# Attention with values and residual kept in SBUF, maxima turned two batches ahead, and their split on Pool

### What is the reference?

```python
B, S, D = 16, 128, 128; H, DH = 16, 8          # F = 512, 8 experts and a shared one
x = x + diffusion(x)                             # laplacians, per-batch factors
x = x + experts(x)                               # silu(x Wg) * (x Wu) Wd, gated, plus the shared one
x = x + lora(x) + lang_embed                     # by the batch's language
q = (side + b_self) @ Wq + bq                    # side = fside_BxSxS_0
k = concat([x + b_prev, side + b_self]) @ Wk + bk
v = concat([x, side]) @ Wv + bv
score_prev = einsum('bhqd,bhkd->bhqk', q, k[:, :, :l1]) * SCALE   # keys at and behind seq_len masked
score_self = (q * k[:, :, l1:]).sum(-1, keepdims=True) * SCALE
w = softmax(concat([score_prev, score_self], -1))
attn = einsum('bhqk,bhkd->bhqd', w[..., :-1], v[:, :, :l1]) + w[..., -1:] * v[:, :, l1:]
return x + attn @ Wo + bo
```

### Which lines change?

Values of the keys, own values and the residual stay in SBUF (`keys_values`, `own_values`, `x3`, the last in the place of `x1`); their DRAM tensors, stores and loads go, and the output is stored from `x3`. The DRAM rows of queries and keys are laid out by pair of batches, so that a partition's four groups of 256 tokens are contiguous; the stores are two for each one of before. The blocks' inner axes change places accordingly. SyncE's loop over pairs is unrolled, with constant addresses. The mask of the keys leaves the scores by key and becomes a bias of the exponential (`mask_col`, picked by Pool); the ones beside the values are set once. The maxima of batches 0 and 1 are turned in the last expert slots, later ones two batches ahead. All four weighings of a batch go to the next body, with eight tiles of probabilities in place of four, and its normalisation and output product follow there and one body later. In the loop VectorE only merges the maxima with the own score; Pool takes the three other steps as four operations, two multiplications by -1, the remainder, and the argument of the own exponential.

```diff
...
+EARLY_TURN = {31: 0, 33: 1}
+EARLY_COPY = {32: 0, 34: 1}
...
-        v_prev_d, v_self_d = v_d[:, :, 0:H * VW], v_d[:, :, H * VW:]
-        x3_d = dram("x3_d", (B, S, D))
 
 
         squares = sb("squares", [128, 2, 128])
...
         x1 = sb("x1", [128, NT, TB, S])
+        x3 = x1
+
+
+        with ExitStack() as values:
+            keys_values = values.enter_context(nc.sbuf_tensor("keys_values", [128, NT, N], F32))
+            own_values = values.enter_context(nc.sbuf_tensor("own_values", [128, NT + 2, N], F32))
...
+            def store_rows(dst, t, places):
+
                 his, lo = places
-                for s in his:
-                    sp.dma_start(of_place[:, s, :, tok], rows_hi[:].bitcast(F32)).then_inc(rows_stored, 16)
-                sp.dma_start(of_place[:, lo, :, tok], rows_lo[:].bitcast(F32)).then_inc(rows_stored, 16)
+                for rows, s in [(rows_hi, s) for s in his] + [(rows_lo, lo)]:
+                    for m in range(TB // PAIR):
+                        to = dst[t * (TB // PAIR) + m].rearrange("(j x) i n -> j x i n", j=GJ)[:, s * DH:(s + 1) * DH]
+                        sp.dma_start(to.rearrange("j r i n -> j (r i) n"),
+                                     rows[:, m * PAIR * S:(m + 1) * PAIR * S].bitcast(F32)).then_inc(rows_stored, 16)
 
             def later_stores(t, side=None):
 
-                n = later_of(t, 0)
-                sp.wait_ge(aux_drained, n + 3)
...
-                sp.wait_ge(aux_drained, n + 5)
-                sp.dma_start(blockwise(x3_d[bass.ds(t * TB, TB)]), x3_stage[:]).then_inc(later_stored, 16)
...
+            def load_blocks(dst, src, p, semaphore):
...
-            load_first(2, 0)
-            later_stores(NT - 1)
-            step(-1, 1, out=False, x3=False)
-            sp.wait_ge(rows_stored, 16 * 3 * 2 * NT)
-            sp.wait_ge(later_stored, 16 * (1 + 2 * NT))
-            with sp.Fori(0, NP // 2 - 2) as g:
-                for m in range(2):
-                    step(g * 2 + m, m)
-            for p in range(NP - 4, NP):
-                step(p, p % 2, first=p + 4 < NP, second=p + 3 < NP, x3=p + 2 < NP)
-            for stored in out_stored:
-                sp.wait_ge(stored, 16 * NP // 2)
+                    sp.dma_start(dst[r, j].bitcast(F32).rearrange("r i n -> r (i n)"),
+                                 src[p, r].rearrange("r i n -> r (i n)")).then_inc(semaphore, 16)
+
+            def load_plain(dst, src, p, semaphore):
+                sp.dma_start(dst[0:ROWS].bitcast(F32).rearrange("r i n -> r (i n)"),
+                             src[p].rearrange("r i n -> r (i n)")).then_inc(semaphore, 16)
+
+            def load_first(p):
+
+                m = p % 2
+                load_blocks(k_blocks[m], k_rows, p, first_loaded[m])
+                sp.dma_start(k_blocks[m][ROWS:ROWS + 1].rearrange("p j i n -> p (j i) n").bitcast(F32),
+                             mask_row[p * PAIR:(p + 1) * PAIR].rearrange("b s -> (b s)").unsqueeze(0).unsqueeze(0)
+                             .to_broadcast([1, H, PAIR * S])).then_inc(first_loaded[m], 16)
+                load_plain(q_plain[m], q_rows, p, first_loaded[m])
+
+            def load_second(p):
+
+                m = p % 2
+                load_blocks(q_blocks[m], q_rows, p, second_loaded[m])
+                load_plain(k_plain[m], k_rows, p, second_loaded[m])
+
+            def store_out(p):
+                sp.wait_ge(out_ready, (p + 1) * PAIR)
+                sp.dma_start(blockwise(out[p * PAIR:(p + 1) * PAIR]),
+                             x3[:].rearrange("p t b s -> p (t b) s")[:, p * PAIR:(p + 1) * PAIR]).then_inc(out_stored, 16)
+
+            def step(p):
+
+                if p + 2 < NP:
+                    sp.wait_ge(s_written, (p + 1) * PAIR * GI)
+                    load_first(p + 2)
+                if 1 <= p < NP - 1:
+                    sp.wait_ge(st_written, p * PAIR * GI)
+                    load_second(p + 1)
+                if p >= 3:
+                    store_out(p - 3)
+
+            sp.wait_ge(mask_stored, 16)
+            sp.wait_ge(rows_stored, ROW_STORES * (2 * NT - 1))
+            for p in range(2):
+                sp.wait_ge(blocks_filled, 2 * (p + 1))
+                load_first(p)
+            for p in range(2):
+                sp.wait_ge(blocks_filled, 2 * (p + 3))
+                load_second(p)
+            for p in range(NP + 3):
+                if p == 2:
+                    later_stores(NT - 1)
+                if p == NP - 4:
+                    sp.wait_ge(rows_stored, ROW_STORES * 2 * NT)
+                step(p)
+            sp.wait_ge(out_stored, 16 * NP)
 
 
 
...
                 for j in range(GJ):
-                    last = mm(pv_ps[n % 2][32 * j:32 * j + 32, i // 2 * S:(i // 2 + 1) * S], v_blocks[n % 2][:, window + 32 * j:window + 32 * j + 32],
-                              probs_t[i][:, j], start=(i % 2 == 0), stop=(i % 2 == 1))
+                    last = mm(pv_ps[32 * j:32 * j + 32, i // 2 * S:(i // 2 + 1) * S],
+                              v_blocks[n % 2][:, window + 32 * j:window + 32 * j + 32],
+                              probs_t[n % 2 * GI + i][:, j], start=(i % 2 == 0), stop=(i % 2 == 1))
                 last.then_inc(pv_written, 1)
...
+
+            def body(b, n, s_next=True):
+
+                for i in range(2):
                     if s_next:
                         scores(b + 2, n + 2, i)
-                    if not first and i < 2:
-                        weigh(b - 1, n - 1, i + 2)
-                    if n >= 2 and i == 0:
-                        project(b - 2, n - 2)
                     scores_t(b, n, i)
-                    if turn_next and i == 0:
-                        turn_max(b + 1, n + 1)
-                    if i >= 2:
-                        weigh(b, n, i - 2)
-                    if not first and i == 2:
-                        turn_pv(b - 1, n - 1)
-                    if not first and i == 3:
-                        turn_attn(b - 1, n - 1)
-                    if isinstance(b, int) and (b, i) in LAST_AUX:
-                        pe.wait_ge(max_copied, b + 2)
-                        later_step(LAST_AUX[b, i], NT - 1)
-
-            pe.wait_ge(max_copied, 1)
-            pe.wait_ge(ones_placed, 32)
-            body(0, 0, first=True)
-            pe.wait_ge(aux_drained, LAST_STEP + 1)
+                last_tile_step(b, 1)
+                if n >= 1:
+                    weigh(b - 1, n - 1, 0)
+                    weigh(b - 1, n - 1, 1)
+                if s_next:
+                    scores(b + 2, n + 2, 2)
+                    scores(b + 2, n + 2, 3)
+                scores_t(b, n, 2)
+                last_tile_step(b, 2)
+                if n >= 1:
+                    weigh(b - 1, n - 1, 2)
+                    weigh(b - 1, n - 1, 3)
+                if n >= 2:
+                    turn_attn(b - 2, n - 2)
+                scores_t(b, n, 3)
+                last_tile_step(b, 3)
+                if n >= 2:
+                    project(b - 2, n - 2)
+                if n >= 1:
+                    turn_pv(b - 1, n - 1)
+                if isinstance(b, int) and b < 2:
+                    pe.wait_ge(aux_drained, LAST_STEP + (1 if b == 0 else 4))
+                if s_next:
+                    turn_max(b + 2, n + 2)
+
+            body(0, 0)
...
             def exp_scores(b, n, i):
-                wait(act, pv_written, (b - 1) * GI + i + 1)
+                if i == 0:
+                    wait(act, pv_written, (b - 1) * GI)
+                    act.wait_ge(mask_picked, b + 1)
                 act.wait_ge(st_written, b * GI + i + 1)
-                activation(probs_t[i][:].rearrange("p j s -> p (j s)"), st_ps[i % 2][:], ACT.Exp).then_inc(exp_done, 1)
+                activation(probs_t[n % 2 * GI + i].rearrange("p j s -> p (j s)"), st_ps[i % 2][:], ACT.Exp,
+                           bias=mask_col[n % 4][:]).then_inc(exp_done, 1)
 
             def place_values(b, n):
 
-                act.wait_ge(v_loaded[n // 2 % 2], loaded(b, n, 1))
-                wait(act, pv_written, (b - 1) * GI)
+                v = keys_values[:].rearrange("p t (b x) -> p (t b) x", b=TB)[:, b]
                 for half in range(HALVES):
                     to = v_blocks[n % 2][:, 2 * half * V_STEP:2 * (half + 1) * V_STEP].rearrange("p (c x) -> p c x", c=HALVES)
-                    activation(to[:, :, 0:128].rearrange("p c (j y) -> p j c y", j=GJ)[:, :, :, 0:VW],
-                               v_prev[n // 2 % 2][:, n % 2, half * H // 2:(half + 1) * H // 2]
-                               .rearrange("p (j c) w -> p j c w", j=GJ), ACT.Identity).then_inc(v_placed, 1)
+                    activation(to[:, :, 0:128].rearrange("p c (j y) -> p j c y", j=GJ)[:, :, :, 0:DH],
+                               v[:, half * D // 2:(half + 1) * D // 2].rearrange("p (j c r) -> p j c r", j=GJ, r=DH),
+                               ACT.Identity).then_inc(v_placed, 1)
 
...
+            def body(b, n, s_next=True):
```

(112 more changed lines are left out.)

218 lines of the change are left out of this document (77 added, 141 removed).

### What does the profiler show before the change?

One profiled execution on the slowest core, in us unless ns is written; L12 is line 12 of the kernel. 1 busy time (PEld: TensorE's weight loads), 2 busy tenths in 40 slices (PEclk: granted clock), 3 DMA queues, 4 the chain that ended last, 5 costly groups with the idle time before them and its releaser, 6 DMA issues.

```text
span 497.1 us, 7804 instructions
## 1 busy us (share of the span) xinstructions
PE 450.9 (91%) x2278; PEld 328.2 (66%) x2278; DVE 344.3 (69%) x634; ACT 267.4 (54%) x544; POOL 191.7 (39%) x187
## 2 busy tenths in 40 slices
PE   6889899789999999999999999999997879978795
PEld 2667678567787887777788776887884434434442
DVE  5398567586777789677778967776875655766562
ACT  2457657465464664546466454646555434545463
POOL 4456676882132533113253311333773121222220
PEclk9689989899999999999999999999999785989889
DMA  5324333220004011000401000032107266455620
GB/s 152 112 79 112 122 86 112 79 67 1 2 7 125 3 63 42 0 0 6 123 2 62 21 1 0 7 104 65 61 22 195 64 176 180 141 168 167 179 74 22
DMA packets 44730, 37.31 MB, mean 75 GB/s; under 512 B 4216, under 2 KB 39196, under 8 KB 44700
## 3 DMA queue, kind: packets, MB, share of 16 engines
q1 hardware_dynamic: 43248, 36.64, 25.4%
q0 software_dynamic: 1024, 0.26, 0.3%
q10 hardware_dynamic: 432, 0.10, 0.1%
HBM read 26.07 MB, written 10.66 MB: 74 GB/s over the span
## 4 chain that ended last, share of the span: by engine, by line
PE 59%; DVE 11%; DMA 8%; SPq 8%; issue 5%; ACT 5%; POOL 3%; ACTq 0%; DVEq 0%
PE acc_ps L550 6%; SPq L460 5%; PE g_ps L550 5%; PE g_ps L552 5%; PE g_ps L551 5%; PE acc_ps L552 5%; PE acc_ps L551 5%; DVE act_lo L1103 4%; DMA w_raw<-in_L_cond_Wu 4%; PE u_ps L550 4%; PE u_ps L552 4%; PE u_ps L551 4%; DVE act_p L1099 3%; PE st_ps L718 3%; PE pv_ps L730 3%
## 5 line engine op out<-in xcount | busy, mean ns | idle before, releaser
L837 ACT ACTIVATE act_p<-g_ps 128x512 f32<-128x512 f32 x144 | 86.1, 598 | 135.4 <-PE g_ps L552 120.2
L1099 DVE TENSOR_TENSOR act_p<-act_p,u_ps 128x512 f32<-128x512 f32 x144 | 98.5, 684 | 72.9 <-PE u_ps L552 45.3
L1103 DVE TENSOR_TENSOR act_lo<-act_p,act_hi 128x512 fp32r<-128x512 f32 x144 | 121.9, 846 | 0.2 <-ACT act_hi L842 0.2
L1305 POOL TENSOR_TENSOR xg_lo<-xg,xg_hi 128x512 fp32r<-128x512 f32 x35 | 50.2, 1433 | 149.4 <-ACT xg_hi L847 149.4
L842 ACT ACTIVATE act_hi<-act_p 128x512 fp32r<-128x512 f32 x144 | 89.8, 624 | 4.8 <-DVE act_p L1099 4.7
L550 PE MATMUL acc_ps<-act_hi,w_split 128*128 128x512 f32 x144 | 62.1, 431 | 15.7 <-DVE act_lo L1103 15.6
L933 ACT ACTIVATE probs_t<-st_ps 128x512 f32<-128x512 f32 x64 | 38.2, 597 | 47.6 <-PE st_ps L718 47.5
L550 PE MATMUL g_ps<-x_hi,w_split 128*128 128x512 f32 (+1 forms) x144 | 58.6, 407 | 1.4 <-DVE x_lo L1128 1.4
L551 PE MATMUL g_ps<-x_lo,w_split 128*128 128x512 f32 (+1 forms) x144 | 57.7, 400 | 0.0
L552 PE MATMUL g_ps<-x_hi,w_split 128*128 128x512 f32 (+1 forms) x144 | 57.6, 400 | 0.0
L550 PE MATMUL u_ps<-xg_hi,w_split 128*128 128x512 f32 x144 | 57.1, 397 | 0.0
(11 more groups left out here) (147 smaller groups left out, 715.9 us busy)
## 6 DMA issues: line engine op xcount, KB each, us to landing
k_blocks<-k_rows SPq DMA_DIRECT2D x32, 96.0 KB
q_plain<-q_rows SPq DMA_DIRECT2D x8, 384.0 KB
q_blocks<-q_rows SPq DMA_DIRECT2D x32, 96.0 KB
k_plain<-k_rows SPq DMA_DIRECT2D x8, 384.0 KB
v_both<-v_d SPq DMA_DIRECT2D x8, 272.0 KB, 3.6
w_raw<-in_L_cond_Wg SPq DMA_DIRECT2D x8, 256.0 KB, 2.9
w_raw<-in_L_cond_Wu SPq DMA_DIRECT2D x8, 256.0 KB, 3.1
w_raw<-in_L_cond_Wd SPq DMA_DIRECT2D x8, 256.0 KB, 2.9
```

Source lines behind the costliest of these rows:

```text
L837: activation(act_p[k % 3][:], g_ps[k % 3][:], ACT.Silu).then_inc(silu_done, 1)
L1099: tt(act_p[k % 3][:], act_p[k % 3][:], u_ps[k % 3][:], ALU.mult).then_inc(prod_done, 1)
L1103: tt(act_lo[k % 3][:], act_p[k % 3][:], act_hi[k % 3][:].bitcast(F32), ALU.subtract).then_inc(act_lo_done, 1)
L1305: tt(xg_lo[e % 3][:], xg[:].rearrange("p b s -> p (b s)"), xg_hi[e % 3][:].bitcast(F32), ALU.subtract)\
```

### How long did it take before?

| what | value |
|---|---|
| time, median of 3 (lowest to highest) | 514.0 us (507.3 to 515.44) |
| the profiled execution: its time, its span | 500.33 us, 497.1 us |
| busy: PE, DVE, ACT, POOL | 450.9, 344.3, 267.4, 191.7 us |
| mean granted TensorE clock | 0.943 |
| 200 to 300 us (experts): PE busy, clock | 97.82 us, 1.00 |
| 400 to 420 us (attention): PE busy, clock | 16.15 us, 0.67 |
| 440 to 460 us (attention): PE busy, clock | 15.44 us, 0.91 |

### Faster or slower?

The kernel now needs 4.2% less time.

The changed kernel took 484.3 us (median of 4 runs, 482.59 to 490.55), the kernel before 510.65 us (median of 4): ratio 0.958, 95% interval 0.944 to 0.972. Run again beside the first experiments, the same pair gave 486.42 and 503.74 us, ratio 0.966 (0.943 to 0.990). Ratios leave out the runs that lie over 1.5% above a kernel's fastest and medians do not, so the two can differ.

A forecast was written before the change was run, and what follows sets the result against it. The prediction took the attention to be held by late blocks from SyncE's full queue, the expert stage by TensorE. Sum: 514 - 19.5 (waits) - 1.5 (looser order) + 2 (end) = 495 us, range 481 to 510.

The forecast's parts named there:

- what a late block costs: Attention: waits for blocks SyncE's full queue brings late, 1.3 us a batch; most of 15 x 1.3 = 19.5 us to go.
- The clock, named as a side effect: Attention: the clock, which falls in stretches with waits for late blocks, should fall less; no size given.
- The undisturbed batch: Attention: batches 5.2 us apart before where no transfer is late; with the change a batch comes to 4.9 to 5.4 us.
- The term of 1.5 us for the looser order: Attention: maxima turned two batches ahead and values weighed a batch later; 1.5 us taken off in the sum.
- End: End of the kernel: one more batch in flight adds about 2 us.
- Pool's steps: Attention: Pool's four steps with hand-overs take about 1.2 us between last maximum and turn, mostly filled by VectorE's normalisation.
- the prediction's strongest way to a slower kernel: Attention: Pool's chain stalls TensorE before every turn, 1.5 us a batch, 517 us; slower by over 2% given 0.07.

### Why was the prediction right, and where its reason failed?

**The outcome.** Forecast were 495 us with a range of 481 to 510 us and 0.72 for faster by over 2%. Measured were 484.3 us against 510.65 us (ratio 0.958, 0.944 to 0.972). The gain was forecast as 19 us and came out as 14 to 26 us: 26 us by the first medians, 17 us by those of the repeated pair (486.42 and 503.74 us), 14.2 us by two profiles of single runs.

**The main cause.** The time was gained by the new order of TensorE's products in a body (its pass over one batch), and for the larger part through TensorE's clock. Since a batch's probabilities are weighed a body later, the weighings stand in two groups of sixteen narrow products. With these groups spread again to eight after each scores product (which also sets the last two scores products apart), the changed kernel took 510.97 us where the kernel before took 502.51 us; with them grouped it is at 0.958 to 0.966 of the kernel before. That is no accident of one trace. A run's time at half clock can be worked out from its span and mean clock, as (1 - clock) x 2 x span:

| kernel | runs | at half clock, us (mean) | mean span, us |
|---|---|---|---|
| before | 29 | 50 to 133 (84) | 501.8 |
| changed | 8 | 33 to 55 (43) | 483.9 |
| changed, weighings spread | 4 | 88 to 143 (112) | 510.5 |
| before, with rows by pair and weighings grouped | 10 | 69 to 101 (85) | 502.9 |

The last row shows that grouping alone is not enough: put into the old order it left the half-clock time where it was and gave 504.71 us against 502.51 us. Which other part of the change has to go with it stays open.

**The step that failed: what a late block costs.** The prediction took 1.3 us a batch, 19.5 us in all, as waits for blocks that SyncE's full queue brings late, and expected them back from larger pieces and from values and residual in SBUF. That the queue was nearly full was right: in the trace of before its issues take 10.9 of the 13.1 us from one group of `k_blocks` to the next (429.41 to 442.48 us), and TensorE waited five times, 9.1 us in all, for blocks or placed maxima. That relief would give the time back was wrong. The old order with 4 KB pieces took 509.45 us against 503.74 us, and with the values and residual out of the queue as well 503.08 us against 502.61 us (ratio 0.987, 0.971 to 1.003). The new order kept its gain with 1 KB pieces (481.7 us) and nearly all of it with 1 KB pieces and loads of the size of the values and residual added (488.05 us). The 1.3 us were an average over two levels of the clock: at the higher one a batch took 5.2 to 5.7 us, at the lower one 8.0 us and more, with TensorE busy throughout. A stay there does not need late blocks to go on: with the 4 KB pieces alone one went on for 39 us behind its last late block (414 to 453 us).

**Why the number came near all the same.** This is in good part luck. The 1.3 us are the distance between the mean batch and an undisturbed one, and an undisturbed one was read where the clock was full. So they held what the low clock cost as well, and a change that raised the clock, for a reason that the prediction did not have, gave back about what late blocks were to give.

**The clock, named as a side effect, was the largest term.** "The clock should fall less" stood in the prediction without a price. Over the 29 runs of the kernel before, a straight line fits: the span is 479 us plus 0.27 us for each microsecond at half clock, within 4 us. The changed kernel's eight runs have 41 us less at half clock, which by this line is 11 us of the 18 us between the mean spans; the other 7 us it is below the line at the same clock. With the weighings spread it lies 1 us above the line, so that both parts of the gain are gone. The line shows that the two go together, not which makes which.

The two traces say the same with fewer us, since the traced run of before was one of its faster ones. At half clock a batch of the old order takes 8.0 us in place of 5.3 us, so a microsecond there loses about 0.34 us; the 98.2 us from the first to the last product of the normalisation have 27.5 us of it before, the 82.2 us of the changed kernel 13.2 us. These 14.3 us make about 4.9 us of the 16.0 us (an estimate from these rows). Waits for transfers fell from 9.1 to 6.3 us (2.8 us), the last three intervals of the pipeline from 13.0 to 10.4 us (2.6 us), the first one from 8.12 to 5.42 us, both at full clock, with 65 products in it before and 47 after (2.7 us), and batches at full clock from 5.2 to 5.7 us to 5.04 to 5.47 us (some 2.5 us). These come to 15.5 of the 16.0 us.

By the Trainium skill, TensorE: Matmul & The Clock Gate, Part 1, "the default state is throttled, and activity releases the throttle". By that rule fewer pauses inside the array's work should bring the clock back sooner. The traces bear this out only in part. Weight loads were under way 60% of a half-clock stretch of the changed kernel, whose stay there was about 10 us, and 47% with the weighings spread, where it was about 50 us. But in the old order with the groups it was 55% in a stay of 24 us, and in the kernel before 52% (2.06 of 4.00 us from 470 us) in one of about 7 us. The profile's busy share of PE, near 100% in all of them, does not tell them apart. What ends a stay is therefore open.

**What was right.** The undisturbed batch: 4.9 to 5.4 us were forecast for every batch and 5.04 to 5.47 us measured where the clock was full; the mean of the fifteen intervals is 5.5 us (5.8 us in the first profile). The term of 1.5 us for the looser order stood in the sum without a working; the full-clock batches give some 2.5 us. End: 2 us forecast for one more batch in flight, 1.4 us measured behind the last product of the normalisation, but the three intervals ahead of it became 2.6 us shorter, which the prediction did not see. **Pool's steps**: 1.2 us were forecast between the last maximum and the turn, 1.25 us measured, of which Pool's way is 0.79 us. The turn's weight load waited for Pool seven times from 395 to 480 us, 2.2 us in all and never over 0.4 us. So Pool did not hold up TensorE by 1.5 us a batch, the prediction's strongest way to a slower kernel: with the three steps back on VectorE the kernel took 489.67 us (ratio 0.976, 0.960 to 0.992), no faster than with Pool.

**What was left out.** The mask as a bias makes each exponential longer: 598 ns before, 687 ns after, 0.36 us of ScalarE a batch. By the Trainium skill, ScalarE: Activation LUTs, What ACT_TABLE_LOAD costs, a [128,1] pointer operand adds about 93 ns to an ACTIVATE; the trace agrees with 89 ns. From 395 to 500 us TensorE's output product now waits 13 times for ScalarE's copy ahead of it, 2.7 us in all, and before it waited once, for 0.4 us. Whether the longer exponentials or the new order makes these waits is not shown, as the mask was not put back alone.

### What carries over to other kernels?

Where TensorE's clock is split in a stage, cost a batch at each level separately: an average over both looks like a wait that could be removed. Try to group short products of one shape, one batch behind what produces them, rather than putting them between wide ones; here undoing this one ordering cost the changed kernel some 25 us of 485 us, more than any load put on the transfer queue. But the same groups in the old order gained nothing, so try such a step together with what surrounds it. And a full queue in the trace is a reason for waits, not yet the price of them: relieve it alone before crediting it.

### What did the runs show of the hardware that was not expected?

- A stay at half clock can go on while TensorE has no idle time in the profile: from about 410 to 460 us with the weighings spread, batches of 8.4 us at a clock of 0.50.
- Issue time on SyncE's queue: four loads of 24 rows with four 1 KB pieces each took 3.80 us with addresses from a register and 3.31 us with constant ones; with one 4 KB piece a row 1.80 and 1.52 us.
- Quicker issue is not quicker placing. The 8 KB transfers of the maxima, on Pool's queue, took 2.6 us (median) and up to 6.2 us to land in the changed kernel, against 2.5 and 5.3 us before; TensorE waited 6.3 us for them in all, the only transfers that it still waited for.
